# First channel mix tiles normed before the attention ends, their repeated statistics dropped, and the first mix made independent of the last context products

## What was changed

Tiles H, 0 and 1 are loaded ten iterations earlier, and their statistics are put at iterations NIT-16, NIT-12 and NIT-8, each followed by its bias operation one iteration later. (Before, H stood at NIT-8, tile 0 at NIT-4, and tile 1 was emitted twice, at the end of iteration NIT-1 and again at NIT.) All three norms now stand ahead of the last block's logarithm, in a third buffer for normed rows that the changed slots leave room for (ten row slots in place of eleven). The transpose of tile 1 gets a bank of its own and follows context product 2. The difference of the first mix waits for an earlier context product (NIT-11 in place of NIT-1). For the last slice the "natural" copy is on ScalarE. The norms of tiles 2 and 3 stand between the first K products' activations and no longer ahead of them, and tile loads stand at the end of a chunk.

```diff
-    x1 = [at("x1_%d" % i, D, F32, K0 + (4096 * i if i < 8 else 20480 + 4096 * i)) for i in range(11)]
-    xn2 = [at("xn2_%d" % i, D, BF16, K0 + 32768 + 2048 * i) for i in range(2)]
+    x1 = [at("x1_%d" % i, D, F32, K0 + (4096 * i if i < 8 else 20480 + 4096 * i)) for i in range(10)]
+    xn2 = [at("xn2_%d" % i, D, BF16, K0 + (32768 + 2048 * i if i < 2 else 61440)) for i in range(3)]
...
     def ahead_dma(n):
-        if n == NIT - 15:
+        if n == NIT - 25:
             for t in ("H", 0, 1):
                 load_tile(t)
...
-        if n == NIT - 9:
+        if n == NIT - 10:
             for t in (2, 3):
                 load_tile(t)
...
     def ahead_stat(n):
-        if n == NIT - 8:
-            pre_stat("H")
-        elif n == NIT - 4:
-            nbias_op("H")
-            pre_stat(0)
-        elif n == NIT - 3:
-            nbias_op(0)
-        elif n == NIT:
-            pre_stat(1)
-            nbias_op(1)
+        for i, t in enumerate(("H", 0, 1)):
+            if n == NIT - 16 + 4 * i:
+                pre_stat(t)
+            if n == NIT - 15 + 4 * i:
+                nbias_op(t)
 
     def ahead_norm():
         norm_act("H")
         norm_act(0)
+        norm_act(1)
...
         def natural(sl, q):
-            nat[sl, q] = P.op("vector", [turned[sl, q]], lambda e: e.tensor_copy(
-                cx[q][0:HW, :], ps[0:HW, 2048 + q * 1024:3072 + q * 1024]))
+            src = ps[0:HW, 2048 + q * 1024:3072 + q * 1024]
+            if sl < NSL - 1:
+                nat[sl, q] = P.op("vector", [turned[sl, q]], lambda e: e.tensor_copy(cx[q][0:HW, :], src))
+            else:
+                nat[sl, q] = P.op("scalar", [turned[sl, q]], lambda e: e.activation(cx[q][0:HW, :], src, AF.Copy))
...
                 sum1(b, 1)
                 sum23(b)
-                if b == NB - 1:
-                    ahead_stat(NIT)
...
     def pre_tr(t):
         i = order[t]
-        tb = i % 2
+        tb = 2 if t == 1 else i % 2
...
-        tx_tok[t] = P.op("tensor", [nm_tok[t], ev_tok[tiles[i - 2]] if i > 1 else e_last], pe)
+        tx_tok[t] = P.op("tensor", [nm_tok[t], ev_tok[tiles[i - 2]] if i > 2 else e_last], pe)
...
         if col == 24:
-            P.op("vector", [ev_tok[2 * c + 1], c_pe[NIT - 1, 1], mix_tok.get(c - 1)], lambda e: e.tensor_tensor(
+            P.op("vector", [ev_tok[2 * c + 1], c_pe[NIT - 11, 1], mix_tok.get(c - 1)], lambda e: e.tensor_tensor(
                 diff[:], xT[cp][:], pT[cp][:], op=OP.subtract))
...
     context(2)
-    context(3)
-    norm_act(1)
-    context(4)
     pre_tr(1)
-    for i in range(5, LAG):
+    for i in range(3, LAG):
         context(i)
...
-    for b in (2, 3):
-        fbank[b] = e_last
+    fbank[2], fbank[3] = ev_tok[1], e_last
...
-    for t in (2, 3):
-        norm_act(t)
     mix(0, 16)
 
     for c in range(8):
         nxt, nx2 = c + 1, c + 2
-        for t in (2 * c + 8, 2 * c + 9):
-            if t < 16:
-                load_tile(t)
         for dj in range(8):
             k_u(c, dj)
...
+            if c == 0 and dj in (4, 6):
+                norm_act(dj // 2)
...
         if nxt < 8:
             mix(nxt, 16)
+        for t in (2 * c + 8, 2 * c + 9):
+            if t < 16:
+                load_tile(t)
```

More of the change, by code:

```diff
@@ L478, in build_nc @@
     row0 = {t: (0 if t == "H" else 1 + 128 * t) for t in tiles}
-    slots10 = (0, 1, 2, 3, 4, 5, 6, 8, 9, 10)
-    xslot = {t: (7 if t == "H" else slots10[t % 10]) for t in tiles}
+    slots9 = (0, 1, 3, 4, 5, 6, 7, 8, 9)
+    xslot = {t: (2 if t == "H" else slots9[t % 9]) for t in tiles}
     order = {t: i for i, t in enumerate(tiles)}
@@ L493, in load_tile @@
         ready.append(run["s_pe"][8 * 32 + (2 * sl + 1 if sl < 8 else 31), 1])
-        if t != "H" and t >= 10:
-            ready.append(out_tok[t - 10])
+        if t != "H" and t >= 9:
+            ready.append(out_tok[t - 9])
         xl_tok[t] = P.dma("sync", "d_xl%d" % sl, ready, lambda e: e.dma_start(
@@ L508, in norm_act @@
         xx = x1[xslot[t]]
-        nm_tok[t] = P.op("scalar", [nb_tok[t], run["s_pe"][8 * 32 + 17, 1], tx_tok.get(tiles[i - 2]) if i >= 2 else None],
-                         lambda e: e.activation(xn2[i % 2][:], xx[:], AF.Identity,
+        nm_tok[t] = P.op("scalar", [nb_tok[t], run["s_pe"][8 * 32 + (17 if i % 3 < 2 else 31), 1], tx_tok.get(tiles[i - 3]) if i >= 3 else None],
+                         lambda e: e.activation(xn2[i % 3][:], xx[:], AF.Identity,
                                                 bias=nbias[:, sl:sl + 1], scale=rstd[:, sl:sl + 1]))
@@ L831, in pe @@
             for j in range(8):
-                r = e.transpose(bank16(tb)[:, j * 128:(j + 1) * 128], xn2[i % 2][:, j * 128:(j + 1) * 128], ident[:])
+                r = e.transpose(bank16(tb)[:, j * 128:(j + 1) * 128], xn2[i % 3][:, j * 128:(j + 1) * 128], ident[:])
             return r
-        tx_tok[t] = P.op("tensor", [nm_tok[t], ev_tok[tiles[i - 2]] if i > 1 else e_last], pe)
+        tx_tok[t] = P.op("tensor", [nm_tok[t], ev_tok[tiles[i - 2]] if i > 2 else e_last], pe)
         if t == "H":
@@ L930, in v_u @@
                 xx[:, 512:1024], xx[:, 512:1024], ft[1][:], op=OP.add))
-            out_tok[t] = P.dma("sync", "d_out%d" % (t % 10), [fin_tok[t]], lambda e: e.dma_start(
+            out_tok[t] = P.dma("sync", "d_out%d" % (t % 9), [fin_tok[t]], lambda e: e.dma_start(
                 out_h.ap()[t * 128:(t + 1) * 128, :], xx[:]))
@@ L996, in build_nc @@
             mix(nxt, 16)
-    done = [out_tok[t] for t in range(6, 16)]
+        for t in (2 * c + 8, 2 * c + 9):
+            if t < 16:
+                load_tile(t)
+    done = [out_tok[t] for t in range(7, 16)]
     def finish(e):
```

## The computation

```python
# hidden_states: (4, 4096, 1024) float32; 8 heads of 128
def _layernorm(x, eps=1e-5):
    return (x - mean(x)) / sqrt(var(x) + eps)

def attn(h):                                  # softmax over the whole sequence, no mask
    q, k, v = h @ Wq + bq, h @ Wk + bk, h @ Wv + bv
    probs = softmax(einsum('bngh,bmgh->bnmg', q, k) / sqrt(1024), axis=-1)   # over the 8 heads g
    return einsum('bnmg,bmgh->bngh', probs, v)

def ffn(x):                                   # channel mix
    x_prev = x shifted by one row, first row zero
    xr = mu_r * x + (1 - mu_r) * x_prev
    xk = mu_k * x + (1 - mu_k) * x_prev
    return sigmoid(xr @ W_r) * (square(relu(xk @ W_k)) @ W_v)

x = x + attn(_layernorm(x))
x = x + ffn(_layernorm(x))
```

## Where the time went without the edit

| what | before |
| --- | --- |
| time, median of 3 runs | 1227.96 us (1223.71 to 1227.98) |
| the profiled execution: its time, the span of its slowest core (core 7) | 1225.7 us, 1224.2 us |
| spans of the eight cores | 1217.6 to 1224.2 us |
| busy share of the span: PE, DVE, ACT | 84%, 75%, 71% |
| 1018 to 1060 us: PE busy, granted TensorE clock | 28.06 of 42.00 us, 0.77 |
| 1060 to 1200 us: PE busy, granted TensorE clock | 140.00 of 140.00 us, 1.00 |
| one statistics operation on half a tile (L242), one norm (L510) | 692 ns, 1263 ns |
| one eviction of a transposed tile (L843, L846) | 1018 ns, 1031 ns |
| the first mix: `xk` (L866), 8 instructions, starting at 1035.85 us | 3.26 us |
| statistics of tiles 2 and 3, then `xr` of the first mix: first start, last end | 1041.29 us, 1050.34 us |

### One profiled run, no edit

How to read it: one execution, slowest core, us unless ns; L and a number is a source line. 1 busy time by engine, 2 the same in 40 slices (tenths; PEclk the granted TensorE clock), 3 DMA queues, 4 the chain that set the end, 5 groups by cost and what they waited for, 6 DMA issues and landing times.

```text
span 1224.2 us, 20687 instructions; the slowest of 8 cores (1217.6 to 1224.2 us)
## 1 busy us (share of the span) xinstructions
PE 1024.1 (84%) x7514; PEld 696.1 (57%) x7514; DVE 913.7 (75%) x938; ACT 869.9 (71%) x1133; POOL 74.3 (6%) x146
## 2 busy tenths in 40 slices
PE   3899999899978778787787778877787785899998
PEld 2444444444556666666666666666666664565654
DVE  4615635545489898899989999999899986676755
ACT  3572242234389999899999999999999983566662
POOL 1200000011000000000000000000000010110000
PEclk9899999989999999999999999999999987899999
DMA  9481121133000232212223023221320445232101
GB/s 284 135 272 52 69 87 55 66 104 97 1 9 10 55 49 55 40 18 56 40 55 49 10 56 49 56 40 19 89 37 1 86 170 173 49 121 70 70 35 70
DMA packets 34502, 87.51 MB, mean 71 GB/s; under 512 B 16460, under 2 KB 16588, under 8 KB 33232
## 3 DMA queue, kind: packets, MB, share of 16 engines
q1 hardware_dynamic: 31040, 71.45, 18.6%
q0 software_dynamic: 3360, 14.70, 7.9%
HBM read 70.40 MB, written 36.73 MB: 88 GB/s over the span
## 4 chain that ended last, share of the span: by engine, by line
PE 69%; ACT 13%; issue 8%; DVE 6%; DMA 2%; SPq 1%; POOL 0%; DVEq 0%; ACTq 0%; POOLq 0%
PE ps L595 18%; PE ps L342 16%; PE ps L660 16%; ACT eg L609 7%; PE ps L904 5%; PE ps L918 5%; ACT rr L643 4%; PE ps L884 4%; DVE cx L689 2%; DMA kst<-wq 1%; PE ps L356 1%; PE ps L565 1%; DMA kst<-wk 1%; PE ps L281 1%; PE ps L684 1%
## 5 line engine op out<-in xcount | busy, mean ns | idle before, releaser
L609 ACT ACTIVATE eg<-ps 128x912 bf16<-128x912 f32 x576 | 511.0, 929 | 35.1 <-PE ps L595 34.7
L595 PE MATMUL ps<-qsl,kT 128*128 128x228 bf16 x2304 | 327.5, 265 | 111.0 <-ACT eg L609 110.4
L660 PE MATMUL ps<-eg,vN 128*128 128x228 bf16 x2304 | 328.8, 269 | 22.7 <-DVE cx L689 16.4
L595 PEld LDWEIGHTS ps<-qsl,kT 128*128 128x128 bf16 x2304 | 197.2, 98 | 197.7 <-issue 172.0
L649 DVE TENSOR_TENSOR eg<-eg,rr 128x3648 bf16<-128x3648 bf16 x144 | 295.6, 2053 | 8.8 <-ACT rr L643 8.6
L660 PEld LDWEIGHTS ps<-eg,vN 128*128 128x128 bf16 x2304 | 230.1, 100 | 36.3 <-issue 26.8
L623 DVE TENSOR_TENSOR d<-eg 128x1824 bf16<-128x1824 bf16 x144 | 159.1, 1105 | 35.8 <-ACT eg L609 34.5
L342 PE MATMUL ps<-xnT,wk 128*128 128x512 bf16 x448 | 102.6, 387 | 1.9 <-ACT xnT L285 1.3
L342 PE MATMUL ps<-wv,xnT 128*128 128x512 bf16 x448 | 99.3, 379 | 1.9 <-ACT wv L219 1.9
L316 DVE TENSOR_TENSOR vN<-ps,bvb 128x512 bf16<-128x512 f32 x56 | 37.0, 684 | 74.9 <-PE ps L342 74.9
L298 ACT ACTIVATE kT<-ps,cvecsb 128x512 bf16<-128x512 f32 x64 | 43.3, 687 | 64.5 <-PE ps L342 53.7
(11 more groups left out here) (72 smaller groups left out, 868.0 us busy)
## 6 DMA issues: line engine op xcount, KB each, us to landing
xt<-x SPq DMA_DIRECT2D x26, 512.0 KB, 3.4
x<-x1d SPq DMA_DIRECT2D x17, 512.0 KB, 8.0
x1d<-x SPq DMA_DIRECT2D x9, 912.0 KB, 9.1
x1d<-cx POOLq DMA_DIRECT2D x18, 456.0 KB, 6.9
out<-x SPq DMA_DIRECT2D x16, 512.0 KB, 2.7
qd<-qst SPq DMA_DIRECT2D x5, 1024.0 KB, 4.0
kst<-wk SPq DMA_DIRECT2D x8, 512.0 KB, 12.7
kst<-wq SPq DMA_DIRECT2D x8, 512.0 KB, 17.6
```

What stands on the lines that cost most here:

```text
L595: r = e.matmul(ps[:, (g // 2) * 512 + (g % 2) * W:(g // 2) * 512 + (g % 2) * W + W], kT[:, k * D + g * 128:k * D + g * 128 + 128], qsl[sl ...
L609: e_act[n, hf] = P.op("scalar", [tok, free], lambda e: e.activation(dst, src, AF.Exp, scale=1.0 / 32.0))
L660: r = e.matmul(ps[:, o:o + W], vN[:, k * D + g * 128:k * D + g * 128 + 128], src[:, (n % 2) * GW + g * W:(n % 2) * GW + (g + 1) * W], star ...
```

## Forecast, written ahead of the run

VectorE and ScalarE set the pace until TensorE runs without gaps after 1060 us. R at about 1044.8 against 1052.28, plus 1.0 us from its first products, gives about 8.5 us less: 1219.5 us, range 1214 to 1225.5.

## Measured

The kernel needs nearly the same time, 0.41% less.

| | before | changed kernel |
| --- | --- | --- |
| time, median | 1225.89 us | 1221.56 us |
| ratio of the undisturbed runs | | 0.9959 (95% interval 0.9944 to 0.9974) |
| the same in us | | 5.0 less (3.2 to 6.9) |
| profiled execution: time; span of the slowest core | 1225.7; 1224.2 (core 7) | 1220.43; 1218.9 (core 0) |
| median span of the eight cores in it | 1220.3 | 1215.1 |

The medians are over nine executions each, one of which before and three after were disturbed (one die slower, at a lower granted clock), so the ratio of the undisturbed ones is the better measure. The kernel became 0.4% faster: less than the 0.7% forecast, inside the range.

What follows compares the result with a forecast made beforehand.

Steps and rivals of the forecast that it cites:

- The cost in the loop: Last attention blocks: three blocks with statistics and a GpSimd wait, 11.05 us against 9.03, put the last `den` 2.4 us later.
- The start of the first mix: After the last attention block: the first mix's difference starts at 1031.1 us in place of 1034.51, gaining 3.4 us.
- ScalarE's way out of the branch: From the last `den` to ScalarE's table load: 9.60 us, taken as the cost of leaving the branch, stays.
- dropping the repeated statistics: End of the attention branch: only lets VectorE leave sooner; needed for the 3.4 us gain, adds none.
- The step to R: Difference to first R product: R waits for `xr` alone, 1031.1 + 1.3 + 3.3 + 5.8 + 3.3, about 1044.8 against 1052.28.
- the statistics of tiles 2 and 3: Between the difference and R: brought forward 2.3 us by moving "natural" off VectorE; 5.8 us in the sum.
- R's first products at full clock: Start of R on TensorE: its first eight products at full clock give another 1.0 us.

Runs made afterwards that it cites:

- the last part: Kernel before with only the last slice's copy on ScalarE and the norms of tiles 2 and 3 between the first K products' activations: 1220.25 us, ratio 0.9958.

## Afterwards

### Why the prediction was right in direction and too large in size

The forecast was 1219.5 us, 8.5 less; the kernel took 1221.56, and by the ratio 5.0 us less (3.2 to 6.9). The chance for a gain over 0.5% stood at 0.58 and for less at 0.36; the gain was 0.41%.

**The main cause.** The path from the last attention blocks to the first V product decides; behind that product every kernel took 163.2 us. On this path the change gained 7.5 us (median of eight cores) and lost 3.1. It gained 4.7 (in the five kernels without the early tiles this stage varies by about 1 us either way) because the first mix's difference starts 14.36 us after the last sum over the heads, for 19.05: with tile 1 normed and transposed early, ScalarE leaves its branch, evicts three tiles back to back, and the mix begins. It gained 2.8 between the first K and the first V product (20.88 to 18.08), mostly by moving the last slice's copy off VectorE: with that copy alone moved this stretch had a median of 17.79 (16.95 on four cores, 18.62 on the four where products ran at the lower clock) and the kernel took 2.1 us less, while moving the norms of tiles 2 and 3 alone left it at 20.81. It lost 3.1 in the attention's last four blocks (38.78 to 41.88): one more block with a tile's statistics, and two more waits of VectorE for GpSimd's reply. With the bias operations three iterations later, so that VectorE no longer waits, the four blocks took 38.72, and the kernel 1217.26 us, 9.2 less than before, for 5.0.

**The cost in the loop was right in kind and too small.** The prediction said that the last sum comes about 2.4 us later, taking a block with statistics at 11.05 us from one row; three such blocks and a plain one, less core 7's own four blocks (39.81 us), give just that. Each took 10.99, but on core 7 two of the blocks before were already long by chance (9.03 and 9.84 for blocks that take 8.91 on most cores). Over eight cores the loss is 3.1.

**The start of the first mix was right.** The prediction kept ScalarE's way out of the branch as it was, and put three evictions of about 5.4 us behind it: table load to difference measured 5.48 us, and the table load came 8.89 us after the last sum (9.04 before). That dropping the repeated statistics gains nothing by itself was right as well: with the repeat alone dropped the time was 1.0001 of before (0.9988 to 1.0014). Whether it was needed for the early start, as the prediction also said, no run shows. The relaxed wait for the last context products, which the change added for this start, is not needed: they end at 1023.3 us and the difference starts at 1028.87, and with the old wait put back (together with the copy on VectorE and the norms in front, 1223.23 us) the difference started no later, 13.79 us after the last sum.

**The step to R failed in two terms.** The prediction added 5.8 us for the statistics of tiles 2 and 3; they took 7.0 on core 7, because GpSimd was issuing the second store of the context when the first tile's statistics reached it (VectorE idle 2.43 us before the bias operation; 1.22 in the kernel with only the copy and the norms moved, where the stores came sooner). The early tiles bring this meeting about, as the rows read: TensorE now finishes the context products early, idles 6.85 us, and transposes the context at the lower clock in 3.63 us, for 1.93 before. No run isolates it. And the prediction added 1.0 us for R's first products at full clock. But R now waits 2 to 3 us for `xr`, on six cores its products then run at full clock, and on cores 0 and 7 some or all of them do not: on core 0, the slowest, the first eight took 441 ns each at a granted clock of 0.51. Counting the start of R, as the prediction did, misses this.

**The base was the wrong core.** All terms were read from core 7, the slowest of that execution because of such low-clock stretches (its last 32 context products took 5.64 us, for 4.2 to 4.6 on six other cores) and of blocks that ran long: its last sum to first R took 38.59 us, the median of the eight 36.76. On core 7 itself the forecast came out well: R was forecast at 1044.8 us and came at 1043.89, and its span fell by 7.7 us. Part of that is luck: the last four blocks began 1.7 us sooner on this core than before (972.15 for 973.88), a lead that already stood 440 us earlier, far ahead of any block that the change touches, and it hid the 1.2 us by which the statistics of tiles 2 and 3 were priced too low. But low clock is no property of core 7; after the change core 0 had it (span 1218.9, median of the cores 1215.1), and the slowest core sets the time. Between the medians of the cores the two profiled executions lie 5.2 us apart.

**The parts do not add up.** The copy and the norms alone, without the early tiles, took 1220.25 us, 0.9958 of before and the same as the whole change; the early tiles alone took 1223.23, 0.9972. The stages suggest why: on top of the last part, the early tiles gain 4.7 us, lose 3.1 in the loop, and lose 1.2 by the meeting of store and statistics on GpSimd (K to V 16.87 without them, 18.08 with them). What remains, 0.4 us, is below what these runs can measure.

Left open: why ScalarE sits idle after its branch, for 4.8 to 7.3 us on the cores of the changed kernel. The brackets often name context products as what ended it, but on five of the eight cores the table load begins clearly before those products end, and with the repeated statistics dropped all eight cores show no wait at all there (4.7 to 6.4 us). No run took the branch away.

### What to carry to other kernels

Before work is moved into a saturated loop, look at the reply that it waits for: here three waits of 0.9 us for a short hop to GpSimd cost 3.2 us of blocks and ate most of what the early statistics had gained, and the cure was to take the reply one block later. Where two engines hold the same products back, moving one wait can show no gain until the other is moved too, as with the norms here; and end the count at the next stage that runs without gaps, not at the first product, since TensorE may give a shorter wait back at half clock. Read the sum from the median of the cores, and do not book a low-clock stretch of the slowest core as a gain: the next execution may have it on another.

### What the runs showed of the hardware that was not expected

A block of the attention takes the same time on every core to 0.02 us (8.91 plain, 9.89 to 9.97 with statistics, 10.98 to 11.06 with statistics and the wait), save for single blocks or pairs that are now and then longer, by up to 1.1 us together. A wait of 4.19 us ahead of R cost more than itself: R's first eight products took 3.27 us in place of 1.89. The same 16 transposes took 1.93 us right behind other products and 3.63 us behind an idle stretch of 6.85. GpSimd's operation on 128 single numbers takes 0.57 us beside an idle VectorE and 2.17 beside its scaling.
